# The first loads of a fused attention stage in another order

**Trace summary.** The page is one execution under the profiler, slowest core; times in us unless marked ns, Lnnn a source line. Parts: engine busy times, 40 slices in busy tenths (PEclk is TensorE's granted clock), DMA queues, the critical chain, the costliest instruction groups (busy, mean ns, idle before and its releaser), DMA issues. The chain is left out here.

```text
span 1233.5 us, 25073 instructions
## 1 busy us (share of the span) xinstructions
PE 1122.2 (91%) x8279; PEld 847.2 (69%) x8279; DVE 917.2 (74%) x2065; ACT 834.9 (68%) x2413; POOL 526.1 (43%) x499
## 2 busy tenths in 40 slices
PE   6899999996894999999999999839999999869798
PEld 4788888884553677777777776617777777635476
DVE  4978888874755566666666668848999999769798
ACT  3677777772573556556665566539888888559897
POOL 3767777762125221222221211048888888500000
PEclk9999999997997999999999999979999999979899
DMA  5333333216964144333333333252433333000134
GB/s 137 88 95 104 103 103 99 89 62 185 289 175 157 56 69 161 114 108 119 117 116 121 115 98 114 79 159 84 125 103 118 100 122 95 25 2 1 35 112 129
DMA packets 127420, 132.04 MB, mean 107 GB/s; under 512 B 23209, under 2 KB 111583, under 8 KB 127167
## 3 DMA queue, kind: packets, MB, share of 16 engines
q1 hardware_dynamic: 119901, 112.17, 30.0%
q0 software_dynamic: 6480, 17.70, 5.2%
q10 hardware_dynamic: 914, 0.59, 0.2%
HBM read 82.78 MB, written 47.64 MB: 106 GB/s over the span
## 5 line engine op out<-in xcount | busy, mean ns | idle before, releaser
L1504 ACT ACTIVATE exp_h<-exp_ps_h,exp_b_now 128x256 f32<-128x256 f32 (+1 forms) x320 | 124.4, 439 | 148.4 <-PE exp_ps_h L1441 144.4
L1405 POOL DMA_INDIRECT exp_xg<-xn,all_token_of x71 | 84.5, 1190 | 309.9 <-PE exp_ps_x L1420 294.8
L1441 PE MATMUL exp_ps_h<-exp_xhi,exp_w_now 128*128 128x256 bf16 (+1 forms) x1280 | 198.3, 265 | 10.6 <-DVE exp_xlo L1534 10.6
L1886 ACT ACTIVATE a_z<-a_ps_sc,a_nmx 128x77 f32<-128x77 f32 x512 | 159.1, 367 | 33.5 <-DVE a_nmx L1988 33.5
L1441 PE MATMUL exp_ps_h<-exp_xlo,exp_w_now 128*128 128x256 bf16 (+1 forms) x640 | 163.2, 265 | 0.0
L1609 DVE TENSOR_TENSOR exp_hlo<-exp_h,exp_hhi 128x512 bf16<-128x512 f32 (+1 forms) x160 | 99.2, 632 | 77.7 <-ACT exp_hhi L1508 75.8
L1441 PEld LDWEIGHTS exp_ps_h<-exp_xhi,exp_w_now 128*128 128x128 bf16 x1280 | 121.7, 100 | 25.6 <-issue 13.0
L1454 PE MATMUL exp_ps_y<-moe_w2s,exp_hhi 128*128 x568 | 134.2, 379 | 1.7 <-DVE exp_y L1626 1.7
L1886 ACT ACTIVATION_READ_ACCUMULATOR a_z<-a_ps_sc,a_nmx 128x1 f32 x512 | 127.4, 249 | 0.0
L1853 PE MATMUL a_ps_o<-a_v_now,a_phi 128*128 128x256 bf16 (+1 forms) x640 | 106.6, 273 | 2.3 <-DVE a_plo L1977 2.3
L1837 PE MATMUL a_ps_sc<-a_k_now,a_xhi 128*128 128x462 bf16 (+1 forms) x384 | 98.4, 341 | 2.1 <-DVE a_xlo L1935 2.1
(11 more groups left out here) (266 smaller groups left out, 2738.4 us busy)
## 6 DMA issues: line engine op xcount, KB each, us to landing
a_stage<-in_L_ffn_W_dram SPq DMA_DIRECT2D x64, 256.0 KB, 3.3
y_slots<-exp_y SPq DMA_DIRECT2D x71, 128.0 KB, 1.7
fold_k<-route_kst SPq DMA_DIRECT2D x16, 308.0 KB, 4.3
fold_v<-route_vst SPq DMA_DIRECT2D x16, 308.0 KB
exp_job_in<-fold_k SPq DMA_DIRECT2D x14, 352.0 KB, 3.3
exp_job_in<-fold_v SPq DMA_DIRECT2D x14, 352.0 KB, 3.2
a_x<-in_x_dram SPq DMA_DIRECT2D x32, 128.0 KB, 2.7
x<-a_xo SPq DMA_DIRECT2D x32, 128.0 KB, 1.7
```

Of the source, the lines that this page charges most:

```text
L1405: pool.indirect_dma_start(out=xg[:, v, u, :], out_offset=None, in_=xn_dram[:, :], in_offset=bass.IndirectOffsetOnAxis(ap=at.bitcast(U32), ...
L1441: mm = pe.matmul(hidden[:, i, f % 2, slots(j)], w1_now[:, v, k, hl, f * P:(f + 1) * P], xx[:, k, slots(j)], start=(q == 0), stop=(q == len ...
L1504: ins = act.activation(h[:, f, slots(j)], hidden[:, i, f % 2, slots(j)], ACT.Gelu_apprx_tanh, bias=b1_now[:, v, f:f + 1])
L1886: ins = act.activation(z[:, u, h * KEYS:(h + 1) * KEYS], ps_sc[:, j, (h - SB[j][0]) * KEYS:(h - SB[j][0] + 1) * KEYS], ACT.Exp, bias=nmx[: ...
```

**Timings so far.**

| | us |
|---|---|
| median of three runs | 1237.63 |
| the profiled execution | 1235.38 |
| its span, first to last instruction | 1233.5 |
| PE busy | 1122.2 (91%) |
| DVE busy | 917.2 (74%) |
| ACT busy | 834.9 (68%) |
| POOL busy | 526.1 (43%) |
| first gather of the stage starts at | 807.72 |
| PE busy between 824 and 860 | 33.10 of 36.00 |
| PE busy between 860 and 1050 | 190.00 of 190.00 |

**Reference program.**

```python
x = x + jnp.tanh(g_xattn[0]) * _L0_xattn_ref(_layernorm(x), ctx_768, ...)
x = x + jnp.tanh(g_ffn[0])   * _L0_ffn_ref(_layernorm(x), ...)      # top-2 of 8 experts
x = x + jnp.tanh(g_xattn[1]) * _L1_xattn_ref(_layernorm(x), ctx_768, ...)
x = x + jnp.tanh(g_ffn[1])   * _L1_ffn_ref(_layernorm(x), ...)      # quantized

def _L1_xattn_ref(query, context, w_q, w_kv, w_out, b_out):          # 16 heads of 64
    q = query @ w_q
    k, v = jnp.split(context @ w_kv, 2, axis=-1)
    scores = jnp.einsum('bhqd,bhkd->bhqk', q, k) * SCALE
    out = jnp.einsum('bhqk,bhkd->bhqd', softmax(scores), v)
    return out @ w_out + b_out
```

**Change tried.** SP issues the first tile's x, waits until both of its gathers have landed, and then issues the first batch's keys, the second tile's x, the two biases and two more tiles' x. The values are issued when the second tile's x is complete, and no longer when the first one's is. On POOL the first tile's power stands ahead of the third tile's gathers.

```diff
-            for r in range(2):
-                load(r, r)
+            load(0, 0)
+            for c in range(TOPK):
+                sp.wait_ge(gathered[0][c], 16)
+            load_keys(0)
+            load(1, 1)
             for i, bias in enumerate((bo, b_next)):
                 sp.dma_start(gbo[:, i, :], bias.partition_broadcast(P)).then_inc(bias_in, 16)
             for r in range(2, AHEAD):
                 load(r, r)
-            load_keys(0)
-            sp.wait_ge(s["x2_done"], 1)
+            sp.wait_ge(s["x2_done"], 2)
             load_values(0)
...
-            for T in range(3):
-                gather(T, T, 0)
+            gather(0, 0, 0)
+            gather(1, 1, 0)
             power(0, 0)
+            gather(2, 2, 0)
             power(1, 1)
```

**Predicted.** The stage's start was taken to wait for the first tile's gathered rows, then the keys; 2.5 us gained at the scores, 2.2 after the second x's chain, so 1237.6 - 2.2 = 1235.4 us, range 1233.6 to 1237.6.

**Effect.** About level: a run takes 0.26% less time than it did.

| | before | after |
|---|---|---|
| median of 20 runs each, us | 1237.12 | 1233.74 |
| lowest to highest, us | 1234.0 to 1240.54 | 1231.96 to 1237.55 |
| ratio, 95% interval | | 0.9974 (0.9965 to 0.9983) |
| span of the profiled execution, us | 1233.5 | 1234.3 |

The kernel is 0.26% faster: 3.2 us by the ratio, 2.1 to 4.3 by its interval. The profiled span after is the longer one, though. The reason lies ahead of the change: in the profiled executions the stage began at 807.08 before and at 810.32 after, with the same code ahead of it. The timeline of the kernel before begins the stage with

The account below looks back on a forecast made before the run.

Parts of the forecast that it names:

- taking the keys out of its way: Stage start: issuing the keys later lands the first tile's second gather near 811.9, 3.9 us earlier.
- the landing time of an undisturbed gather: First tile's second gather, issued at 808.97: a gather's median of 2.9 us, against 6.7 us before.
- the limit of the first scores: First scores: keys issued at about 812.0 and 812.4 limit them; start near 818 instead of 820.53, 2.5 us gained.
- their low part: Key loads: the low part takes 5.5 us with the second tile's gathers still flowing, landing near 818.
- the second limit: First maximum: second tile's x, landing behind the keys near 818.2 at the earliest, leaves 2.2 us, or 1.5 us if later.
- its chain to the layernorm: DVE, second tile: first add to layernorm takes 2.5 us and stands ahead of the first tile's maximum, giving 821.2.
- The power ahead of the third gather: POOL: with this order, DVE's chain to the split first tile ends near 816.5.
- The pipeline passed the shift on whole: After the stage's start: PE is busy throughout, so an earlier first score should reach the end whole.
- the later values and third gathers: Loads issued later by the change: the values and the third tile's gathers have several microseconds of room.
- A change within 0.2%: Whole kernel: time within 0.2% of before, chance 0.51; faster by over 0.2% (below 1235.15) 0.43, slower 0.06.
- The way to the slow side: Second tile's x lands after 820.3, crowded by keys and biases; DVE's later work comes 1 us later: 1238.6 us.

**Why the prediction was right in its sum and wrong about what stood in the gather's way.**

**The main cause.** The kernel became faster because the first tile's gathered rows land earlier. DVE's first add moved from 8.73 to 4.78 us behind the stage's first load, and 2.4 of these 3.95 us reach the end. What held the gather up before was mainly the two small bias loads that SP had queued beside it, in which all 128 rows are read from the same 1 KB of HBM; the change moves them behind it. With only these two loads put back ahead, the first add went from +4.78 to +6.54, and the time (ratio 0.9992, 0.9982 to 1.0001) could not be told from the kernel before. With three tiles' x put back ahead instead, which is 384 KB against 256 KB, it went to +5.16 only, and the kernel stayed 0.21% faster. With biases and x loads both ahead it stood at +7.88, so beside the x loads the biases cost 2.72 us (+7.88 against +5.16 without them), the largest share of the 3.95 us; with the keys directly behind them, as before, it stood at +8.73. In the three traces with at most one more x load ahead the first add came at +4.74 to +4.80, so these differences are far above the scatter. The single shares, 1.76 for the biases, 0.38 for the x loads and 0.85 for the keys, leave 0.96 us that only biases and x loads together cost; what causes this was not tested.

**The step that failed: "taking the keys out of its way" frees the gather.** The gather's landing was forecast 3.9 us earlier, and it came 3.95 us earlier, but the keys carried only 0.85 us of that: with nothing but SP's wait ahead of the keys added to the kernel before, the first add was still at +7.88. That the number came out all the same is luck as far as the reason goes: the forecast used the landing time of an undisturbed gather, and the change put the biases and the other x loads behind the gather along with the keys, which the prediction did not count. Three stretches of the trace of the kernel before show why (start and end, us, busy time of each engine, granted clock, DMA share, GB/s):

```profile
807.08:809.40 2.32, 0.00 (x0) 0.00 (x0) 0.00 (x0) 0.00 (x0) 1.38 (x2) 0.53 0.45 131
809.40:812.80 3.40, 0.00 (x0) 0.00 (x0) 0.00 (x0) 0.00 (x0) 2.49 (x4) 0.50 0.61 108
812.80:815.80 3.00, 0.00 (x0) 0.00 (x0) 0.00 (x0) 0.00 (x0) 1.81 (x2) 0.50 1.03 375
```

The keys were issued at 809.8 and 810.3, but from 809.4 to 812.8 the engines moved 108 GB/s, and the fast stretch begins only near 812.8, when an undisturbed gather (2.9 us in the median) would already have landed. The DMA view of the same slow stretch, 809.4 to 812.8, has the packets by queue (packets, MB, share of 16 engines):

```profile
DMA packets 303, 0.37 MB, mean 108 GB/s; under 512 B 39, under 2 KB 272, under 8 KB 303
...
q1 hardware_dynamic: 256, 0.24, 45.6%
q0 software_dynamic: 47, 0.13, 15.5%
```

256 packets of SP's queue (q1) make 0.24 MB, about 1 KB each, which fits the rows of x and of the biases and not those of the keys, 2,464 bytes each; POOL's gathers (q0) got 0.13 MB through, the size of one gather, in 3.4 us. In the microsecond behind it, 812.8 to 813.8, packets are still mostly of 1 KB, and yet the rate is three times as high:

```profile
DMA packets 261, 0.31 MB, mean 314 GB/s; under 512 B 37, under 2 KB 225, under 8 KB 261
```

So the slow stretch is not slow by its packet size, and the transfer that was named by its size was in this stretch itself still waiting in the queue.

The Trainium skill, in "DMA: Bandwidth & Descriptors", section "Queues, rings and completion order", has each DMA engine alternate between the queues that have work, a packet at a time. By that rule a gather on POOL's queue shares every engine with whatever SP has queued, slow packets too. The trace of the kernel before agrees in that both queues progress in the slow stretch, 0.24 MB and 0.13 MB of it. Two other traces do not: from +2.0 to +4.0 POOL's queue moved nothing while SP's moved 0.15 MB with the biases alone put back ahead, and 0.71 MB with the keys issued first; the changed kernel's gathers moved 0.24 MB in that time. So what the loads ahead cost a gather is for a good part a later start, and why it starts later is open.

**The gather's landing is not a question of order alone.** The keys do hold the gather up when they are really ahead of it: without SP's wait, with the keys issued at +0.4 and +0.9 and the biases behind them, the first add was at +7.75 and the first maximum at +15.35. With the keys issued this early, SP's wait is worth 1.45 us at the first maximum of these two traces.

**The terms that held.** The keys were forecast to become the limit of the first scores at +10.9 (818); they did, at +10.53, after 5.4 us for their low part where 5.5 was used. The second tile's x, issued behind the keys, was forecast at +11.1 and as the second limit; it came at +10.81, and its chain to the layernorm took 2.57 us where 2.5 was used. It left 2.39 us at the first maximum, where 2.2 was said. That it was the limit is shown: with this load ahead of the wait, the maximum came 0.68 us earlier. The power ahead of the third gather, named as a condition, was worth 0.11 us at the first scores. The pipeline passed the shift on whole (2.45 us at the first normalisation, 2.4 at the end), and the later values and third gathers show no wait in the trace.

**The time.** 1235.4 us was forecast with a gain of 2.2 us; measured were 1233.74 us and 3.2 us (2.1 to 4.3). The time lies 0.14 us above the low end of the stated range (1233.6). Of the 1.66 us between forecast and measurement, 0.51 us is the kernel before, 1237.12 us in 20 runs where the forecast started from 1237.63. The traces have 2.4 us, so that about 0.8 us of the measured ratio is not found in them and may be its uncertainty. A change within 0.2% was called likeliest (0.51, against 0.43 for a larger gain); it came out at 0.26%. The way to the slow side, a second x that lands later than the +13.2 at which it was used before, did not happen: it was in at +10.81.

**What to carry to other kernels.**

When a gather or any first load lands late, look at the rate in the stretch in which it is late, and at the packets of each queue there, before blaming the largest transfer: here a busy share of 0.6 at 108 GB/s went with 1 KB packets while the biases were due in the queue, and right behind it packets of the same size, of x, reached 314 GB/s together with the gathers. See also from when on the late load's own queue moves anything. Put bias broadcasts and other loads that are wanted late behind the load that releases the first compute; here two of 128 KB cost more than three tiles of x. And compare stages in two traces from a common event, as the start of this stage alone differed by up to 4.0 us between executions of the same code.

**What the runs showed of the hardware that had not been expected.**

Loads that read one 1 KB row for all 128 partitions ran much slower than loads of 128 different rows with the same number of packets of the same size: twelve slices in a row of 68 to 96 GB/s with them, 123 to 410 GB/s in most slices with x rows and gathers. That the common source row is the reason is only argued; no run gave the biases separate rows.

POOL's queue, which starts to move about 2 us behind the stage's first load in the changed kernel, moved nothing before +4.0 where the biases or the keys were issued from +0.4 on, though the engines were only 43% busy with the biases. Behind three tiles' x it started on time, and in the kernel before, with the biases issued from +0.85 on, at about +2.3. No run tested why.

The moment at which TensorE's granted clock rose, counted from the first scores, differed between kernels with the same matmuls. In the kernel before the first scores started at 820.53 and in the kernel with the wait alone at 821.16, in both after 18 us in which PE did only two transposes. The stretches of the one (granted clock is the third number from the end)

```profile
820.53:824.00 3.47, 3.44 (x10) 1.37 (x11) 2.65 (x7) 0.72 (x1) 1.72 (x3) 0.50 1.03 321
824.00:825.50 1.50, 1.50 (x10) 0.92 (x9) 0.57 (x1) 1.47 (x10) 1.40 (x2) 0.90 0.05 16
```

and of the other

```profile
821.16:824.00 2.84, 2.84 (x8) 1.18 (x9) 1.30 (x5) 0.00 (x0) 2.27 (x3) 0.50 1.16 352
824.00:825.70 1.70, 1.70 (x6) 0.60 (x4) 0.33 (x1) 1.33 (x9) 1.45 (x3) 0.50 0.54 181
825.70:827.00 1.30, 1.30 (x9) 0.81 (x7) 0.80 (x2) 0.62 (x5) 1.00 (x2) 0.90 0.08 19
```

show the half clock (1.2 GHz) for at least 3.5 us in the first case and at least 4.5 us in the second. In the kernel without the wait it lasted at least 5.0 us, and with the biases ahead at least 5.5 us. From the first scores to the first normalisation these four kernels took 9.23, 9.73, 9.94 and 10.13 us, in the order of their slow stretches. The order does not hold for all eight: with three tiles' x ahead, at least 3.0 us of half clock go with 9.71 us, and POOL waited for the biases there. So the clock is the likely reason, though not shown alone, that the kernel with the wait alone, level with the kernel before at the first maximum (+16.31 and +16.29), was 0.8 us behind it at the first normalisation. What sets the moment was not tested; a single trace can carry up to a microsecond of it.
